# Attention weights read from the PSUM bank of their transposition in two transformer-conv layers

**Trace summary.** The page is one execution under the profiler, slowest core; times in us unless marked ns, Lnnn a source line. Parts: engine busy times, 40 slices in busy tenths (PEclk is TensorE's granted clock), DMA queues, the critical chain, the costliest instruction groups (busy, mean ns, idle before and its releaser), DMA issues. The chain is left out here.

```text
span 3346.9 us, 36087 instructions
## 1 busy us (share of the span) xinstructions
PE 1751.0 (52%) x9674; PEld 1456.9 (44%) x9674; DVE 1829.9 (55%) x4829; ACT 1570.4 (47%) x3049; POOL 2101.4 (63%) x2157
## 2 busy tenths in 40 slices
PE   1265575565566666623333335355766553556554
PEld 1154565564344444423333334344655433445543
DVE  5767688868487777721111115255555642555546
ACT  1155565561399888610000002355766513657655
POOL 2576777760177777747777752777777037777760
PEclk9656776777788888866565567677778766778777
DMA  3532333322422222211111133444444044444430
GB/s 88 109 86 70 77 85 75 79 72 59 119 54 53 53 54 53 54 50 53 53 52 53 53 42 103 130 125 125 129 125 123 5 120 131 124 125 132 124 109 20
DMA packets 176188, 279.84 MB, mean 84 GB/s; under 512 B 52270, under 2 KB 105767, under 8 KB 176001
## 3 DMA queue, kind: packets, MB, share of 16 engines
q0 software_dynamic: 82784, 199.15, 22.7%
q1 hardware_dynamic: 92379, 76.79, 8.5%
q10 hardware_dynamic: 838, 1.60, 0.2%
HBM read 253.00 MB, written 25.19 MB: 83 GB/s over the span
## 5 line engine op out<-in xcount | busy, mean ns | idle before, releaser
L1553 POOL DMA_INDIRECT A<-tab,i x832 | 818.3, 983 | 447.4 <-issue 253.0
L1345 POOL DMA_INDIRECT A<-tab,A x832 | 791.4, 951 | 458.3 <-issue 253.1
L1378 PE MATMUL ps<-A 128*128 128x128 f32 x1664 | 346.7, 393 | 519.3 <-DMA A<-tab,A 514.8
L721 POOL DMA_INDIRECT A<-tab,A x465 | 470.4, 1012 | 216.0 <-issue 140.3
L1378 PEld LDWEIGHTS ps<-A 128*128 128x128 f32 x1664 | 320.5, 296 | 554.5 <-issue 554.4
L1686 DVE TENSOR_TENSOR A<-A,ps 128x1024 f32<-128x1024 f32 x104 | 127.0, 1221 | 511.6 <-DMA A<-tab,i 499.9
L1641 PE MATMUL ps<-A 128*128 128x132 f32 x1664 | 300.4, 353 | 123.3 <-ACT A L1590 100.8
L1623 PE MATMUL ps<-A 128*128 x1664 | 281.6, 340 | 154.8 <-ACT A L1573 154.3
L1641 PEld LDWEIGHTS ps<-A 128*128 128x128 f32 x1664 | 277.4, 256 | 165.5 <-issue 165.1
L1623 PEld LDWEIGHTS ps<-A 128*128 128x128 f32 x1664 | 270.2, 254 | 166.0 <-issue 163.7
L1400 DVE TENSOR_SCALAR A<-iota_row,A 128x128 f32<-128x128 f32 x416 | 88.3, 300 | 434.4 <-PE ps L1378 421.6
(11 more groups left out here) (421 smaller groups left out, 3341.0 us busy)
## 6 DMA issues: line engine op xcount, KB each, us to landing
A<-dl_dram SPq DMA_DIRECT2D x104, 256.0 KB
A<-tab,A POOLq DMA_INDIRECT x1297, 2.5
hid<-dl_dram SPq DMA_DIRECT2D x59, 256.0 KB, 3.4
A<-tab,i POOLq DMA_INDIRECT x832, 2.8
tab<-A SPq DMA_DIRECT2D x5, 768.0 KB, 8.4
A<-tab SPq DMA_DIRECT2D x9, 384.0 KB, 6.3
tab<-A SPq DMA_DIRECT2D x2, 1536.0 KB, 5.9
tab<-A SPq DMA_DIRECT2D x5, 512.0 KB, 7.1
```

The lines of the kernel that those rows point to most:

```text
L721: g.indirect_dma_start(out=ring_b[n % NR0][:, k, 0:WA0], out_offset=None, in_=tab0, in_offset=bass.IndirectOffsetOnAxis(ap=i0[:, s:s + 1], ...
L1345: g.indirect_dma_start(out=rows_b[n % 4][:, k, :], out_offset=None, in_=table, in_offset=bass.IndirectOffsetOnAxis(ap=idx[:, s:s + 1], axis=0)
L1378: last = pe.matmul(psf[:, ds(tiles[k], P)], oh_b[n % 2][:, k * P:(k + 1) * P], rows_b[n % 4][:, k, :], start=False, stop=False, skip_group ...
L1553: g.indirect_dma_start(out=rows_b[n % NROW][:, k, :], out_offset=None, in_=tab3, in_offset=bass.IndirectOffsetOnAxis(ap=i3[:, s:s + 1], ax ...
```

**Starting point.**

- time, median of 3: 3352.82 us
- profiled execution: 3348.73 us, span 3346.9 us
- mean granted TensorE clock: 0.726
- GpSimd busy: 2101.4 us (63%)
- VectorE busy: 1829.9 us (55%)
- TensorE busy: 1751.0 us (52%)
- ScalarE busy: 1570.4 us (47%)
- gather issues of the two changed layers (L1553): 832, 818.3 us busy
- weighting of the values (L1695): 104, 1214 to 1226 ns each, 2209.7 to 3318.7 us

**Task.**

```python
def _transformer_conv(x, src, dst, Wq, bq, Wk, bk, Wv, bv, Ws, bs):   # HEADS = 4, CH = 32
    q = (x @ Wq + bq).reshape(N, HEADS, CH)
    k = (x @ Wk + bk).reshape(N, HEADS, CH)
    v = (x @ Wv + bv).reshape(N, HEADS, CH)
    alpha = (q[dst] * k[src]).sum(-1) / jnp.sqrt(jnp.asarray(CH, x.dtype))
    amax = jax.ops.segment_max(alpha, dst, num_segments=N)
    ea = jnp.exp(alpha - amax[dst])
    denom = jax.ops.segment_sum(ea, dst, num_segments=N)
    a = ea / jnp.maximum(denom, 1e-16)[dst]
    out = jax.ops.segment_sum(a[:, :, None] * v[src], dst, num_segments=N)
    return out.reshape(N, HEADS * CH) + x @ Ws + bs

h = relu(_transformer_conv(x, src, dst, ...0))
h = relu(_transformer_conv(h, src, dst, ...1))
```

**Modification.** L1695 takes its weights from bank 7 of PSUM, where the transposition left them with the 104 slots of one head next to each other, and no longer from the copy `WTc`, where the 4 heads of one slot are next to each other. The copy is still made, since ScalarE reads it to put the weights beside the values (L1578). The next block's transpositions overwrite bank 7 only after the last group of this block has been weighted. Work, order and waits are otherwise as they were.

```diff
                     def weigh(m):
                         vq = val_b[m % NVAL][:, :, 0:D].rearrange("p k (h c) -> p k h c", c=C)
-                        wq = WTc[:, (m % GC) * G * H:(m % GC + 1) * G * H].rearrange("p (k h) -> p k h", k=G)
+                        wq = ps[:, SCR, 0:RB * H].rearrange("p (h s) -> p s h", h=H)[:, (m % GC) * G:(m % GC + 1) * G, :]
                         v.wait_ge(s_vc, m + 1)
                         v.tensor_tensor(vq, vq, bc(wq.unsqueeze(3), [P, G, H, C]), ALU.mult).then_inc(s_wt, 1)
```

**Estimate beforehand.** GpSimd's gather issues were taken to bound a changed layer while it gathers; about 20 us of holds under L1695 would go, 3352.8 - 20 = 3333 us, 8 times in 10 between 3325 and 3343 us.

**Outcome.** Faster: a run takes 0.71% less time than it did.

The changed kernel takes 3329.31 us (median of 4 runs, 3325.21 to 3331.06) against 3352.05 us for the kernel before (4 runs). The ratio is 0.9929, with a 95% interval of 0.9916 to 0.9943: 0.71% faster, some 24 us.

The account below looks back on a forecast made before the run.

Parts of the forecast that it names:

- What bounds the layers: Changed layers while gathering: GpSimd bounds them, with only 0.30 us of issue time between issues; VectorE and ScalarE wait for rows.
- The mechanism: Issues starting inside L1695: a GpSimd SBUF access waits while VectorE reads two SBUF tensors, 1.96 us instead of 0.95.
- The one row that it read for the operand in PSUM: An issue starting inside L1686, same size as L1695 but one operand in PSUM, keeps its 0.95 us.
- The sum: Gathers overlapping weighting: some 3.3 us for each of 6 blocks in both layers, about 20 us, all on the path.
- The block that was read: One block's timeline: L1695 accounts for 0.31 + 1.01 + 0.85 + 0.79 us; elsewhere 0.03 to 0.08 us once per group.
- The long issues under the block-end scans: SBUF scans at the block's end: they stay, about 1.3 us; less gain if shifted issues met more of them.
- The stretch after the last gather: After the last gather ScalarE sets the pace, about 3.66 us per group against VectorE's 2.75: nothing gained or lost.
- The weighting kept its duration: L1695 itself should keep its 1.22 us, as L1686 does.
- the way to slower: Strided PSUM broadcast read makes L1695 3.7 us: 40 us more less 20 gained, 3373 us; slower by over 0.3%: 0.04.

**Why the prediction was right.**

**The cause of the gain.** The kernel became faster (3352.05 to 3329.31 us) because GpSimd's gather issues are no longer held by VectorE's weighting of the values. When that multiplication read both operands from SBUF, an issue that started while it ran and more than about 0.15 us ahead of its end (the earliest 0.08 us after its start) ended only 0.82 us after it, up to 1.96 us long instead of 0.95. Over the two layers this was 21.3 us of holds; with the weights read from PSUM it is 0, the busy time of the 832 issues fell from 818.3 to 796.0 us, and the two gather stretches became 11.7 and 10.6 us shorter. That the memory of the operand is the cause was shown by putting the weights back into SBUF in exactly PSUM's layout: the kernel then took 0.9996 of the time before (0.9984 to 1.0007), with issues of up to 1.97 us and 17.2 us of holds.

**What bounds the layers.** The prediction said that GpSimd's issues, 0.30 us apart, set the length of a changed layer while it gathers. They do: the stretches shortened by 22.3 us in sum, as much as the issues did. A further product of about 1.02 us per group on VectorE, with an operand in PSUM, left the time at 0.9933 of the kernel before, where the changed kernel has 0.9929, so VectorE had the time to spare.

**The mechanism.** The prediction read from two kinds of rows of the kernel before, issues that met the weighting and issues that met the equally long product with an operand in PSUM, that two SBUF operands are what holds an issue. The one row that it read for the operand in PSUM was weak evidence: that issue started 0.25 us ahead of the product's end, where a hold would have cost about 0.1 us. The whole trace bears the reading out: in the kernel before 95 issues started inside such a product and more than 0.15 us ahead of its end, and the longest took 0.96 us. Cutting the weighting into two instructions of 684 ns let a held issue go after 1.43 instead of 1.96 us, so the hold is by instruction. The Trainium skill, page "SBUF — State Buffer", section "Who interferes with whom", states that a VectorE instruction with two SBUF inputs contends with a GpSimd instruction that reads SBUF, while one with at most one SBUF input, outside certain fast modes, does not. The trace agrees, if a gather issue counts as such a GpSimd instruction: 0 of 35 issues held under the weighting with PSUM, 32 of 32 with SBUF. The Trainium skill, same page, section "SBUF: two separate sides", has it that whichever of the two starts first gets the shared ports for its whole instruction, and the other fully blocks. For holds on GpSimd the trace agrees (issues end 0.82 us after VectorE's instruction). The other way round it does not: where an issue had started 0.02 to 0.04 us ahead of an added product on two SBUF tensors, the product took at most 1032 ns against its median of 1025 and was not held for the issue's 0.95 us. The weighting, too, stayed at 1214 to 1226 ns.

**The sum.** About 3.3 us per block, read from one block and taken times 6, gave 20 us, against 21.3 us of holds and 22.3 us of busy time, of which about 2 us are the drift that untouched gathers show as well (791.4 to 789.5 us). The time is 3329.31 us where 3333 was forecast. The block that was read had 2.96 us under its long issues, and its short holds once per group made up the rest, 3.6 us in all where the sum took 3.3. That one block could stand for six was not checked beforehand: the six had 3.0 to 4.7 us each, so the sum came close partly by the choice of the block.

**What was expected to stay.** The long issues under the block-end scans, which still read two SBUF tensors, did stay: 8.3 us before, 8.4 us after. They did not grow with the shifted timing, as the prediction thought they might. The stretch after the last gather is 94.5 us in both kernels. The weighting kept its duration (1216 to 1211 ns), so the way to slower, a PSUM read at a third of the speed, did not happen.

**Where sizes were off.** In the experiments the mechanism gave less than expected twice. Halving the weighting gained 6.7 us by the ratio instead of 11: the holds in the first 5 groups of the blocks fell from 15.8 to 8.9 us, but the short ones of the later groups rose from 5.5 to 8.7 us, likely by the 0.06 us that the two halves take longer. An added product on two SBUF tensors cost 5.6 us instead of 10 to 35, since in 48 of 78 groups the issues started about 0.3 us ahead of it and then in its last 0.16 us, where next to nothing is held. A hold depends on where the issues start relative to VectorE's instruction, and the gathers tie those two together; a count that takes them as independent comes out too high.

What stays open: which access of the issue wants SBUF. Reading the column of row numbers for the gather is the likely one (the trace names it, `i`, as an input of each issue), but it was not tried.

**What to carry to other kernels.**

Where GpSimd's gather issues set the pace, look for issues longer than their median and for the VectorE instruction they started in: if it reads two SBUF tensors, give it an operand that still lies in PSUM, even when a copy in SBUF exists and VectorE itself gains nothing. Compare the mean with the median of the issues (983 with 949 ns here, 28 us over 832 issues) for the most that can be had; 8.3 us of it lay under the scans and stayed. If no operand can move, shorter instructions give back part of it (6.7 us of some 24 here, by the ratios), as each hold ends with the instruction.

**What the runs showed of the hardware that was not expected.**

- A gather issue that started 0.04 us ahead of a product on two SBUF tensors kept its 0.95 us, and so did those that started 0.01 us after it; one that started 0.05 us after it lasted 1.79 us. No issue was slowed in part: under the weighting every held one ended 0.81 to 0.83 us after VectorE's instruction, under the long scans 0.75 to 0.76 us after it.
- Back-to-back VectorE instructions on two SBUF tensors do not keep GpSimd out: the issue held by the first half of the weighting ended 0.82 us after that half and only 0.22 us after the second, which followed at once. A hold through both would have ended it 0.82 us after the second.
- The hold is lopsided. The issues lost up to 1.01 us each, while the weighting stayed at 1214 to 1226 ns and the extra product never took more than 1071 ns, 0.05 us above its median of 1025, even beside issues that started just before it or 0.01 us after it.
- A product of 128x832 elements takes 1020 ns with an operand in PSUM and 1025 ns with both in SBUF, and the weighting 1211 against 1216 ns: with this pattern, repeated 32 times along the innermost dimension for the weighting, PSUM costs VectorE nothing.
